# Low parts taken from PSUM, joint transfers to the stacks, frames first, and GpSimd tile by tile, in a pipelined audio tower

## The edit

It has four parts.

1. Rests from PSUM. The copy `full` is gone. ScalarE writes `hi` alone, and VectorE takes `lo = (PSUM + bias) - hi` in one instruction from the ring bank; the bank is free when both have read it. `hi` and `lo` of Q and K lie side by side in `parts`.
2. Joint transfers. One transfer carries a part of Q and the part of K beside it, so a stack takes 12 transfers in place of 24, all after the fourth low part.
3. Frames first. The first clip's samples are loaded ahead of the constants. The folding of the weights goes from the program's head to the head of iteration -1, behind the first clip's frames, and uses the score banks. The wait for the one-hot rows (`choice_in`) goes to the first matmuls that read them. ScalarE and GpSimd start without the folded weights.
4. GpSimd's seven kinds of instruction over 128x640 are issued as five of 128x128, each signalled on its own, and VectorE's statistics wait tile by tile.

The last hunk of the diff shows one of the seven places of part 4. The ring for `stage` also grows from 2 to 3 places.

```diff
-        hi = sb("hi", [P, 2, C], F32R)
-        lo = sb("lo", [P, 2, C], F32R)
-        full = sb("full", [P, 2, HALF[0][1]])
+        parts = sb("parts", [P, 4, C], F32R)
+        hi = (parts[:, 0, :], parts[:, 2, :])
+        lo = (parts[:, 1, :], parts[:, 3, :])
...
             if n >= BANKS:
                 engine.wait_ge(ring_free, n - BANKS + 1)
+                name, j, part = plan.order[n - BANKS]
+                if name[0] in "qk":
+                    a, w = int(name[-1]) - 1, int(name[0] == "k")
+                    engine.wait_ge(split[a], 4 * j + qk_order(a, w, part))
...
-        def staged(engine, it, a, off, w, part):
+        def staged(engine, it, a, off, part):
             other = off - 2 if a == 0 else off + 1
             if part == 0 and (0 <= it.index + other < B):
-                engine.wait_ge(stacked[1 - a][w], batch(it, other, 192, 192))
+                engine.wait_ge(stacked[1 - a], batch(it, other, 192, 192))
...
         def _(sp):
+            sp.dma_start(xt[:], xT[0]).then_inc(x_in, 16)
             sp.dma_start(mat[:], mats).then_inc(consts_in, 16)
             sp.dma_start(col[:], cols).then_inc(consts_in, 16)
             sp.dma_start(row[:], rows_in.unsqueeze(0).broadcast_to((P, NROW, D))).then_inc(consts_in, 16)
-            sp.dma_start(xt[:], xT[0]).then_inc(x_in, 16)
...
-            def send_stack(it, a, w, offset):
-                alone(sp, split[a], qk_count(it, offset, a, w, 1))
+            def send_stack(it, a, offset):
+                alone(sp, split[a], batch(it, offset, 4, 4))
                 to = stack[a][(it.parity + offset) % 2]
-                for s, from_ in enumerate(((hi, hi, lo), (hi, lo, hi))[w]):
+                for s, pair in enumerate((slice(0, 3, 2), slice(0, 4, 3), slice(1, 3))):
                     for h in range(H):
                         sp.dma_start(
-                            to[s * DK:(s + 1) * DK, w, h, :].bitcast(F32),
-                            from_[h * DK:(h + 1) * DK, w, :].bitcast(F32),
-                        ).then_inc(stacked[a][w], 16)
+                            to[s * DK:(s + 1) * DK, :, h, :].bitcast(F32),
+                            parts[h * DK:(h + 1) * DK, pair, :].bitcast(F32),
+                        ).then_inc(stacked[a], 16)
...
         def _(pe):
             pe.wait_ge(consts_in, 48)
...
-            pe.wait_ge(prep_v, 15)
-            pe.wait_ge(prep_g, 7)
-            pe.wait_ge(choice_in, 64)
+            def prepare():
+                first, second = scores[:, 0, 0:512], scores[:, 0, 512:1024]
...
+                pe.wait_ge(prep_v, 15)
+                pe.wait_ge(prep_g, 7)
...
             def turn(it, back, phase, i):
+                if i == 0 and it.index + off < 2:
+                    pe.wait_ge(choice_in, 64)
...
             def body(it):
+                if it.index == -1:
+                    prepare()
...
         @block.scalar
...
-                    staged(act, it, a, off, w, part)
-                    act.activation(hi[:, w, lo_c:lo_c + n_c], from_, ACT.Identity, bias=bias).then_inc(rounded[a], 1)
-                    kept(act, it, a, off, n)
-                    act.activation(full[:, (n - 1) % 2, 0:n_c], from_, ACT.Identity, bias=bias).then_inc(ring_free, 1)
+                    staged(act, it, a, off, part)
+                    act.activation(hi[w][:, lo_c:lo_c + n_c], ring[:, number % BANKS, 0:n_c], ACT.Identity,
+                                   bias=bias).then_inc(ring_free, 1)
...
         @block.vector
...
-                    dve.wait_ge(rounded[a], n)
                     done(dve, it, off, name, part)
-                    staged(dve, it, a, off, w, part)
-                    dve.tensor_tensor(lo[:, w, lo_c:lo_c + n_c], full[:, (n - 1) % 2, 0:n_c],
-                                      hi[:, w, lo_c:lo_c + n_c].bitcast(F32), ALU.subtract).then_inc(split[a], 1)
+                    staged(dve, it, a, off, part)
+                    dve.scalar_tensor_tensor(lo[w][:, lo_c:lo_c + n_c],
+                                             ring[:, plan.unit_number(it, off, name, part) % BANKS, 0:n_c], bias,
+                                             hi[w][:, lo_c:lo_c + n_c].bitcast(F32), ALU.add, ALU.subtract).then_inc(split[a], 1)
...
             def residual(it, off):
-                pool.tensor_tensor(hh[:], xf[:], hxp_t[:, 1], ALU.add).then_inc(hh_ready, 1)
+                for t in range(NT):
+                    pool.tensor_tensor(hh[:, t, :], xf[:, t, :], hxp_t[:, 1, t, :], ALU.add).then_inc(hh_ready, 1)
```

More of the change, by code:

```diff
@@ L36 @@
 BANKS = 3
+STAGES = 3
 S0, S1 = 198, 512
@@ L39 @@
 NORM = 11
-STEPS = (NORM, NORM + 1 + NT, NORM + 4 + NT)
+STEPS = (NORM, NORM + 2 * NT, NORM + 4 + NT)
 KS = 3 * DK
@@ L172, in __init__ @@
         self.number = {}
+        self.order = []
         for j in range(-2, self.last):
@@ L180, in __init__ @@
                                 self.number["turned", q, j - back + self.T_OFF[q], i] = len(self.number)
+                                self.order.append(("turned", j - back + self.T_OFF[q], i))
                     for name, off, part in self.slot_units(it, phase, slot):
                         self.number[name, j + off, part] = len(self.number)
+                        self.order.append((name, j + off, part))
     def has(self, it, offset):
@@ L314, in build @@
         prob = sb("prob", [P, RING, H, 256])
-        stage = sb("stage", [P, 2, 2, 256])
+        stage = sb("stage", [P, STAGES, 2, 256])
         attnT = [sb(f"attnT{a}", [P, C]) for a in (1, 2)]
@@ L343, in build @@
         spill_out, spill_in = sem("spill_out"), sem("spill_in")
-        stacked = [[sem(f"stacked_{w}{a}") for w in "qk"] for a in (1, 2)]
+        stacked = [sem("stacked1"), sem("stacked2")]
         limits_in = [[sem(f"limits_in{a}_{half}") for half in (0, 1)] for a in (1, 2)]
@@ L421, in take @@
                     if it.index + off >= 1:
-                        engine.wait_ge(hx_ready, batch(it, off, 2, 0))
+                        engine.wait_ge(hx_ready, batch(it, off, 2 * NT, 0))
                     i = copy(hraw[:, 0:4, :], o.rearrange("p (t f) -> p t f", t=4))
@@ L442, in take @@
                     else:
-                        engine.wait_ge(z_biased, batch(it, off, 1, 0))
+                        engine.wait_ge(z_biased, batch(it, off, NT, 0))
                 tiles = ((0, 4), (4, 5))[part]
@@ L461, in qk_parts, with qk_order @@
             return a, w, bias, HALF[part]
-        def qk_count(it, off, a, w, part):
-            return batch(it, off, 4, (2 * w + part if a == 0 else 2 * part + w) + 1)
-        def staged(engine, it, a, off, w, part):
+        def qk_order(a, w, part):
+            return (2 * w + part if a == 0 else 2 * part + w) + 1
+        def staged(engine, it, a, off, part):
             other = off - 2 if a == 0 else off + 1
             if part == 0 and (0 <= it.index + other < B):
-                engine.wait_ge(stacked[1 - a][w], batch(it, other, 192, 192))
[L473 to L479, removed]
+                engine.wait_ge(stacked[1 - a], batch(it, other, 192, 192))
         def iterations(body):
@@ L523, in body @@
                     if it.index - 3 >= 0:
-                        alone(sp, h2_ready, batch(it, -3, 1, 1))
+                        alone(sp, h2_ready, batch(it, -3, NT, NT))
                     alone(sp, spill_out, batch(it, -2, 16, 16))
@@ L539, in body @@
                 if plan.has(it, -4):
-                    alone(sp, out_ready, batch(it, -4, 1, 1))
+                    alone(sp, out_ready, batch(it, -4, NT, NT))
                     full_rows = (NT - 1) * P
@@ L545, in body @@
                 if plan.has(it, -3):
-                    alone(sp, h2_ready, batch(it, -3, 1, 1))
+                    alone(sp, h2_ready, batch(it, -3, NT, NT))
                     sp.dma_start(h2_old[:], h2[:]).then_inc(h2_kept, 16)
                 if plan.has(it, 1):
-                    send_stack(it, 0, 0, 1)
-                    send_stack(it, 0, 1, 1)
+                    send_stack(it, 0, 1)
                 if plan.has(it, 0):
@@ L566, in _ @@
             pe.wait_ge(consts_in, 48)
[L567 to L576, removed]
-            pe.wait_ge(prep_v, 15)
-            pe.wait_ge(prep_g, 7)
-            pe.wait_ge(choice_in, 64)
+            def prepare():
+                first, second = scores[:, 0, 0:512], scores[:, 0, 512:1024]
+                for n, w in enumerate((wq2, wk2, wv2)):
+                    pe.matmul(first[:, n * P:(n + 1) * P], wo1, w, start=True, stop=True)
+                pe.matmul(second[:, 0:1], wa, ln_b, start=True, stop=True)
+                pe.matmul(second[:, 1:2], wo1_turned, bv1, start=True, stop=True).then_inc(prep_p, 1)
+                pe.wait_ge(prep_v, 6)
+                for n, w in enumerate((wq2, wk2, wv2)):
+                    mm = pe.matmul(second[:, 2 + n:3 + n], w, bo1, start=True, stop=True)
+                mm.then_inc(prep_p, 1)
+                pe.wait_ge(prep_v, 13)
```

(87 more changed lines are left out.)

12 lines of the change are left out of this document (3 added, 9 removed).

## The computation

```python
h = mdct(x)                                  # frames * window @ cosines: [32, 626, 128]

# attention part, 4 heads of 32, on a = ln(h)
Q1, K1, V1 = heads(a, Wq1, bq1), heads(a, Wk1, bk1), heads(a, Wv1, bv1)
s = Q1 @ K1.T / sqrt(32)
s = where(s >= fifth_largest_of_row(s), s, -inf)
local = merge(softmax(s) @ V1) @ Wo1.T + bo1
Q2, K2, V2 = heads(local, ...), heads(local, ...), heads(local, ...)
glob = merge(softmax(Q2 @ K2.T / sqrt(32)) @ V2) @ Wo2.T + bo2
h = h + ln(a + glob) * gamma + beta

# expert part, on f = ln(h); expert e takes a fixed block of tokens
xa = (ln(f) * ln_g + ln_b) @ attn_w.T + attn_b + f
y = gelu(xa @ fc1[e].T + fc1_b[e]) @ fc2[e].T + fc2_b[e]
h = h + gelu(y @ next_w.T + next_b)
```

## The kernel as it stood

| what | value |
|---|---|
| span of the profiled execution | 2769.5 us |
| time of the profiled execution | 2771.63 us |
| TensorE (PE) matmuls busy | 2578.5 us, 93% |
| VectorE (DVE) busy | 2145.7 us, 77% |
| ScalarE (ACT) busy | 1718.7 us, 62% |
| GpSimd (POOL) busy | 1203.6 us, 43% |
| mean granted TensorE clock | 0.969 of full |
| chain that ended last | PE 66%, SyncE's queue 9%, ACT 8%, DVE 7% |

### Its profile

How to read it: one execution, slowest core, us unless ns; L and a number is a source line. 1 busy time by engine, 2 the same in 40 slices (tenths; PEclk the granted TensorE clock), 3 DMA queues, 4 the chain that set the end, 5 groups by cost and what they waited for, 6 DMA issues and landing times.

```text
span 2769.5 us, 69575 instructions
## 1 busy us (share of the span) xinstructions
PE 2578.5 (93%) x26322; PEld 1923.0 (69%) x26322; DVE 2145.7 (77%) x3794; ACT 1718.7 (62%) x3390; POOL 1203.6 (43%) x2059
## 2 busy tenths in 40 slices
PE   4779999999999999999999999999999999999984
PEld 3556777777777777777777777777777777777653
DVE  2578888888888788888888888888888888888630
ACT  1345676666666666666666666666666666666643
POOL 3113344555434455544445554344555434453433
PEclk8779999999999999999999999999999999999987
DMA  3123323333332333233333333322333333333111
GB/s 82 44 63 91 86 69 90 93 83 76 100 90 79 81 99 82 71 100 91 80 79 100 83 83 88 99 76 75 100 86 85 81 100 80 82 84 79 46 47 31
DMA packets 123450, 224.01 MB, mean 81 GB/s; under 512 B 31120, under 2 KB 51152, under 8 KB 123088
## 3 DMA queue, kind: packets, MB, share of 16 engines
q1 hardware_dynamic: 123120, 219.58, 30.4%
HBM read 49.22 MB, written 31.23 MB: 29 GB/s over the span
## 4 chain that ended last, share of the span: by engine, by line
PE 66%; SPq 9%; ACT 8%; DVE 7%; issue 5%; POOL 3%; DMA 2%; POOLq 0%; DVEq 0%; ACTq 0%
PE ring L607 14%; PE product L627 11%; PE product L631 9%; SPq L507 8%; PE scores L593 7%; PE ring L694 5%; PE scores L594 4%; PE ring L669 4%; PE ring L698 3%; PE ring L677 2%; DVE top L821 2%; DVE most L824 2%; ACT prob L734 2%; ACT gT L765 2%; PE ring L684 1%
## 5 line engine op out<-in xcount | busy, mean ns | idle before, releaser
L734 ACT ACTIVATE prob<-ring 128x512 f32<-128x512 f32 (+3 forms) x1600 | 879.7, 589 | 463.1 <-PE ring L607 394.0
L821 DVE MAX8 top<-scores 128x8 f32<-128x626 f32 (+1 forms) x640 | 502.1, 805 | 160.7 <-PE scores L594 157.5
L824 DVE TENSOR_REDUCE most<-scores 128x1 f32<-128x626 f32 (+1 forms) x640 | 494.9, 802 | 118.5 <-PE scores L594 116.3
L627 PE MATMUL product<-prob,val 128*32 128x256 f32 (+1 forms) x7680 | 531.8, 348 | 5.6 <-DVE prob L871 3.4
L631 PE MATMUL product<-prob,ones 128*32 128x256 f32 (+1 forms) x7680 | 519.5, 342 | 0.0
L871 DVE SCALAR_TENSOR_TENSOR prob<-prob 128x1024 f32<-128x1024 f32 (+3 forms) x480 | 476.9, 1014 | 23.6 <-ACT prob L734 23.4
L1040 POOL TENSOR_TENSOR gz<-gz,h_old 128x640 f32<-128x640 f32 x32 | 49.4, 1543 | 859.9 <-ACT gz L768 859.9
L883 DVE RECIPROCAL stage<-stage 128x128 f32<-128x128 f32 (+1 forms) x320 | 295.2, 924 | 108.8 <-ACT stage L744 108.7
L631 PEld LDWEIGHTS product<-prob,ones 128*32 128x32 f32 (+1 forms) x7680 | 243.7, 111 | 109.4 <-issue 4.1
L627 PEld LDWEIGHTS product<-prob,val 128*32 128x32 f32 (+1 forms) x7680 | 198.5, 109 | 153.5 <-issue 44.8
L913 DVE TENSOR_TENSOR lo<-full,hi 128x242 fp32r<-128x242 f32 (+1 forms) x256 | 185.2, 724 | 103.6 <-ACT hi L755 53.9
(11 more groups left out here) (141 smaller groups left out, 5208.3 us busy)
## 6 DMA issues: line engine op xcount, KB each, us to landing
spill<-hx SPq DMA_DIRECT2D x32, 640.0 KB, 3.7
hxp<-spill SPq DMA_DIRECT2D x32, 640.0 KB, 4.0
stack1a<-hi SPq DMA_DIRECT2D x256, 78.2 KB, 2.1
stack1b<-hi SPq DMA_DIRECT2D x256, 78.2 KB, 2.1
stack2a<-hi SPq DMA_DIRECT2D x256, 78.2 KB, 2.1
stack2b<-hi SPq DMA_DIRECT2D x256, 78.2 KB, 2.1
expert<-experts SPq DMA_DIRECT2D x32, 514.5 KB, 3.9
h_old<-h SPq DMA_DIRECT2D x32, 320.0 KB, 4.5
```

The source lines that it names most:

```text
L627: pe.matmul(product[h * DK:(h + 1) * DK, 0, 0:n_c], val[a][0:m, j, h * DK:(h + 1) * DK], weights[:, h, :], start=(j == 0), stop=False)
L734: act.activation(prob[0:m, plan.place_in(phase, b, BLOCKS, RING), heads[0]:heads[-1] + 1, 0:n_c], ring[0:m, n % BANKS, 0:len(heads) * n_c] ...
L821: dve.max(top[0:m, k, :], src).then_inc(scores_free, 1)
L824: dve.tensor_reduce(most[0:m, k:k + 1], src, AX.X, ALU.max, negate=True).then_inc(scores_free, 1)
```

## On the chip

The edit hardly moved the run time (+0.45%).

The changed kernel took 2785.14 us (median of 20 runs, 2776.74 to 2789.82), beside 2771.81 us for the kernel before in the same sessions: ratio 1.0045, 95% interval 1.0032 to 1.0057. It is slower by half a per cent, where 2732 us had been forecast.

The account below looks back on a forecast made before the run. TensorE was taken to set the steady pace, with the ends a chain. From 2769.9 us, 30 for the head and 8 for the middle were taken off, giving 2732 us, range 2714 to 2754.

Parts of the forecast that it names:

- TensorE bounds the middle, and only its waits can be won or lost: Middle, 320 to 2600 us: TensorE idles about 57 of 2280 us; only part of 44 us of score-bank waits can return.
- The head gives 30 us: Head, up to the filled pipeline: earlier first matmuls, a shorter first stack queue and its later passages, -30 us in all.
- the 11 us forecast: Head: with weight preparation behind them, the first frame's matmuls start near 6.5 us instead of 17.36, about -11 us.
- The joint transfers: Head, first stack: twelve joint issues take 7.5 us where 24 take 15, sent after the last rest, about -7 us.
- the later passages of the queue: Head, filling the pipeline: such a transfer queue is passed twice more, for 3 to 7 us each.
- The middle gives 8 us: Middle: ScalarE loses its second copy, VectorE's rest shortens, and a little of VectorE's lateness goes, -8 us.
- The price of a held bank, 0.3 us at each of 256 halves, 77 us: Ring's three banks, held until VectorE takes the rest, stop TensorE: 77 us lost, 2817 us; slower by over 0.5%: 0.04.
- The rest from PSUM takes about 600 ns: Middle, VectorE's rest of the long half: 1144 ns before, nearer 600 from PSUM without the copy.
- GpSimd tile by tile is off the path, 0 us: GpSimd's 1681 ns instructions become five of perhaps 450, 0.6 us longer each, off the path except in the tail: 0.
- The tail gives 0: Tail: GpSimd's pieces are on the path there, but a statistic can start earlier: 0.

## Looking back

### Why the prediction was wrong

The main cause of the loss is that two parts of the change multiply each other's cost. The ring bank of a Q or K half is now held until VectorE has taken the rest, and GpSimd's instructions in short pieces hold VectorE up for 4.25 us in 23 of 28 iterations, right ahead of such a rest. Against the kernel with both of these undone (2731.58 us), the held bank alone took 2742.91 us, the short pieces alone 2737.69 us, and both together 2785.14 us. At that place TensorE waits 0.47 us for a score bank and 0.73 us for the ring bank. The changed kernel's own trace shows the price without another run: its 23 iterations with the hold-up take 81.85 to 82.01 us, and three in which VectorE's product comes 0.22 to 0.24 us ahead of GpSimd's pieces take 80.28 to 80.31 us. The waits do not account for all of it. Of the 38.5 us in the middle between the changed kernel and the one with GpSimd's wide instructions back, 24.6 us are idle time of TensorE and 13.9 us busy time of the same matmuls, whose ends are modelled. That part stays open.

Point by point:

- **TensorE bounds the middle, and only its waits can be won or lost: right in the main.** Its matmuls are the same 26322. Its waits went from about 51 to 103 us between 320 and 2600 us, but the middle lost 37.8 us and not 52, as the matmuls' busy time moved too.
- **The head gives 30 us: right in kind, too large.** It gave 21.0 us. Moving the preparation behind the frames gave the 11 us forecast (6.67 us in place of 17.36). The joint transfers and the later passages of the queue were the terms that were mis-sized. The twelve take 7.88 us to issue against 15 for 24, but the 24 had been started before K was ready, and each of the twelve carries 156.5 KB and lands 3.7 us after its issue, where those of 78.2 KB took 2.1. From the last rest to the first score matmul the time fell from 14.2 to 11.6 us, 2.6 us and not 7. The chain from the first frame's matmuls to that rest gave 2.1 us that had not been forecast. All that follows in the head gave 5.6 us, where two later passages of such a queue had been put at 3 to 7 us each, 12 in the sum.
- **The middle gives 8 us: wrong, and this is the step that failed.** It lost 37.8 us. The prediction named the held bank as a danger and put it aside, since VectorE mostly stood waiting for ScalarE ahead of the rests. That misread a total: only 19 of the 40 long halves showed such a wait, and none of it says how late VectorE is at the others. TensorE is stopped for 1.18, 0.38 and 0.70 us at three fixed places, besides the one behind the product. The order of the pieces is fixed, so these waits come back in 26 or 27 of 28 iterations.
- **The price of a held bank, 0.3 us at each of 256 halves, 77 us: close to the sum of the waits by luck, and not what they cost.** The four ring waits make 75.6 us, but they are four places of eight, of 0.38 to 1.18 us each. With GpSimd's wide instructions back, 61.0 us of them remain, and yet an iteration is only 0.46 us (13 us in all) longer than in the kernel with both parts undone. TensorE is idle for 32.5 us more there, and its matmuls are busy for 19.6 us less. Its waits for the score banks fell from 42.7 to 15.9 us; why the busy time fell no run shows. With the same wait added to the kernel before, where GpSimd holds up the very subtraction that frees the bank (2.97 us), the kernel took 2874.32 us, 3.8% slower.
- **The rest from PSUM takes about 600 ns: right (607 ns), but in the changed kernel nothing was saved.** The 1144 ns of before were no cost of the instruction. In nearly every iteration one subtraction stood 2.7 to 3.4 us while GpSimd ran. With PSUM as one of its inputs it took 0.62 us at most, and the hold-up goes to the next instruction with two inputs in SBUF, a product of 128x114 that takes 0.27 us by itself.
- **GpSimd tile by tile is off the path, 0 us: wrong as long as banks are held.** Its own length was right: 457 ns a piece, 0.6 us more for a row of five. The cost is VectorE's. The two additions of the front took 4.19 us in place of 3.05, and they began 0.07 us ahead of VectorE's product and not 1.2 us ahead. That the longer pieces before them on GpSimd moved them fits this, and was not run by itself. With only those two put back the product, still at their start, was held up 3.13 us and the kernel took 2760.6 us. With ScalarE's copy restored the short pieces cost 6 us, which the intervals (0.9865 to 0.9906 and 0.9843 to 0.989) don't tell from nothing.
- **The tail gives 0: near enough.** It took 1.7 us more.

The Trainium skill says on the page "SBUF — State Buffer", section "Who interferes with whom", that a VectorE instruction with two inputs in SBUF contends with a GpSimd instruction that reads SBUF, and that one with at most one SBUF input, outside the modes that use two ports, doesn't. The trace agrees for the products and the rests: products of two SBUF inputs took up to 4.29 and 4.30 us in the two forms of the instruction, and the 256 rests with one input in PSUM at most 0.62 us, five of which started inside such a stretch of GpSimd. A conversion with one SBUF input was held up too, and the section counts conversions among the instructions that can use two ports; whether this one did, no run here shows. The section "Summary: rules for kernel authors" of the same page says that the second to issue is blocked until the first finishes. Here it was blocked through ten of them, 4.25 us, and the measurement decides.

What the parts that stayed are worth in the middle: with rests and GpSimd as before, an iteration takes 79.87 us in place of 80.35, and the kernel 2731.58 us. That this is the time that had been forecast for the whole change is a coincidence. Joint transfers and the third place of the stage were not separated.

### What to carry to other kernels

Before a slow engine is given a buffer to free, look at its lateness place by place and not at its mean: in a fixed order, the same late place returns in every iteration. A cheap copy on an engine with time to spare (here 135 us of instructions on ScalarE) can be worth its price because it keeps the two engines apart. Here it was worth 47 us beside GpSimd's short pieces, and 11 us beside the wide instructions. Before GpSimd's instructions are split, look at which VectorE instruction with two SBUF inputs runs beside them, and keep such stretches short and apart from the instructions that free buffers.

### What the runs showed of the hardware

- A VectorE instruction with two SBUF inputs that starts inside a back-to-back stretch of GpSimd's instructions with two inputs was let in only at the end of the stretch: 4.25 us through ten short ones, 3.13 us through two wide ones, 1.97 us when it came 1.2 us into them. Splitting the instructions opened no gap for it. When the same product started 0.24 us ahead of the stretch it took 0.40 us. Beside a stretch of five GpSimd instructions with one input (1068.86 to 1072.19 us in the changed kernel) a product of 128x256 took 0.46 us, and 0.42 us elsewhere. The page "GPSIMD Engine Reference" of the Trainium skill, section "2.1 Instruction dispatch", says that the cores of GpSimd go on to the next instruction without waiting for each other. That would leave no gap between two of them, but no run here shows it.
- It need not be a large instruction, nor one with two inputs: a conversion of 128x16 within SBUF took 3.41 us in the same way, and 0.17 us elsewhere. Other one-input instructions were not held up: in the changed kernel 60 reciprocals and 107 statistics started inside such stretches, and took at most 0.94 and 0.30 us.
- Transfers from SBUF to SBUF of 32 partitions with twice the bytes (156.5 KB in place of 78.2) took as long to issue (7.88 us for twelve, 0.66 us each, beside 0.63 us), but 3.7 us to land in place of 2.1.
